# Twelve slots for x instead of eight, and scratch tiles that are reused in place

## The chip, the core and the metric

The kernel runs on one core of one Trainium2 chip. The metric is the device time of one execution in microseconds; lower is better. Each timed execution gives one number, and the median of several is quoted.

## The reference

The input x is 32 sequences of 512 tokens with 256 features. The output is x plus two branches, both fed by the layer norm `xn` of x:

```
h      = layer_norm(xn, gamma, beta)
keys   = h @ Wk.T + bk ;  values = h @ Wv.T + bv
kw     = exp((keys @ Wka.T + bka) / sqrt(256))
kw     = kw / cumsum(kw, axis=tokens)
attn   = cumsum(kw * keys, axis=tokens) * values
ffn    = mx_quantize_fp6(xn) @ mx_quantize_fp6(Wf).T + bf     # scales per 32 features
out    = x + attn + ffn
```

## The kernel before, in words

One **tile** is one whole sequence: 512 tokens, held as 128 partitions x 4 x 256 values (512 KB). The five engines run one stream each, written out by hand, and meet only in semaphores. A step n of an engine works on several tiles at once, because the work is pipelined over steps:

- **VectorE (DVE)**, in this order in a step: statistics of tile n+5 (`tile_stats`, L962, writes `bn`), running sum of the weights of tile n, first half (`sum_weights(0)`, L1021), `tile_mean_var` (L971), `finish(0)` (L1041: adds the result bank of tile n-2 into its place in `xs`), `sum_weights(1)`, `finish(1)`, `block_max` (L1046), `block_scale`, `attend(0)` (L1034), `pool_keys(0)` (L1026), `z_low(0)` (L952), `attend(1)`, `z_low(1)`, `pool_keys(1)`. In every fourth step there are also the small instructions of `radicand`, `halve` and `refine` for a group of four tiles (the `refine` instructions run over into the step behind).
- **TensorE (PE)**: `score(0)`, `key(0)`, `score(1)`, `turn_back(0)` (L458), `key(1)`, `turn_back(1)`, `value(0)`, `turn_z(0)`, `value(1)`, `turn_z(1)`, `feed(0)`, `feed(1)` (L430 to L438). `score(0)` of the next step waits for `z_low(1)` of this one (`zlo_done`); its first matmul is L418. `feed(0)` waits for the transposed tile `d_turned`.
- **ScalarE (ACT)**: `weight` (writes `w`), `take_keys` (writes `keys`), `log_sum` and `inv_sum` (write `w_sum_ln`, `w_sum_inv`), `normalise`, copies.
- **GpSimd (POOL)**: `quantise`, `weigh_keys` (`keys_w` = keys x w), `divide` (`pooled_in` = keys_w x w_sum_inv), `dequantise`, `d_low`.
- **SyncE (SP)** issues every DMA. In step n: wait for both `finish` of tile n-2, issue its store (L350), wait until that store has landed, issue the load of tile n+6 into the same slot (L355), then wait for `d_low` of tile n and issue the DMA transpose that makes `d_turned` (L328).

Steps 4 to 23 of the engines are a hardware loop of five turns with four steps each, in which slots (tile number modulo the ring) and semaphore values are computed in registers; the other steps are written out. Below, the four steps of a loop turn are called B, C, D and A in order of their number modulo 4 (0, 1, 2, 3): D is the step with `radicand` and `halve`, A the one that begins with the last of the `refine` instructions, and B the first of the loop's body.

Of the kernel before, what the change touches and what calls it, by code (L numbers as in the profile page):

```python
# [34 lines left out]
P = 128  # L35
# [14 lines left out]
ALU = mybir.AluOpType  # L50
ACT = mybir.ActivationFunctionType
AX_X = mybir.AxisListType.X

UNROLL = 4
X_RING = 8
Z_RING = 4
GROUP = 4
AHEAD = 5
# [2 lines left out]
def build(nc, x, wk, bk, wka, bka, wv, bv, gamma, beta, wf, bf, out):  # L61
# [14 lines left out]
    with ExitStack() as ctx:  # L76
        def sb(name, shape, dt=F32):
            return ctx.enter_context(nc.sbuf_tensor(name, shape, dt))
# [214 lines left out]
        def _(sp):  # L293
# [37 lines left out]
            def step(n, k):  # L331
                if runs(n, -2):
                    s = k - 2
                    place = xs[:, (n - 2) % X_RING]
                    result = out[n - 2].rearrange("(j p) d -> p j d", p=P)
                    more = not isinstance(n, int) or n + X_RING - 2 < B
                    finished, was_stored, was_loaded = 2 * (n - 2) + 2, 16 * ((n - 2) // UNROLL) + 16, 16 * ((n - 2) // UNROLL) + 32
                    if not isinstance(n, int):

                        for value in (finished, was_stored, was_loaded):  # L340
                            sp.compute_val(value)

                    if k == LAST:
                        sp.wait_ge(res_done, finished - 1)
                        sp.dma_start(result[:, :J // 2], place[:, :J // 2]).then_inc(stored[s % UNROLL], 16)
                        sp.wait_ge(res_done, finished)
                        sp.dma_start(result[:, J // 2:], place[:, J // 2:]).then_inc(stored[s % UNROLL], 16)
                        return
                    sp.wait_ge(res_done, finished)
                    sp.dma_start(result, place).then_inc(stored[s % UNROLL], 16)  # L350
                    if more:

                        sp.wait_ge(stored[s % UNROLL], was_stored)
                        sp.wait_ge(x_in[s % UNROLL], was_loaded)
                        sp.dma_start(place, x[n + X_RING - 2].rearrange("(j p) d -> p j d", p=P)).then_inc(x_in[s % UNROLL], 16)  # L355


            for n in range(LOOP0):
                step(n, n)
                turn_d(n, n)  # L360
            load_turns = (B - X_RING + 2 - LOOP0) // UNROLL
            with sp.Fori(0, load_turns) as turn:
                for k in range(UNROLL):
                    step(turn * UNROLL + (LOOP0 + k), LOOP0 + k)
                    turn_d(turn * UNROLL + (LOOP0 + k), LOOP0 + k)
            for n in range(LOOP0 + load_turns * UNROLL, LAST + 1):
                step(n, n)
                turn_d(n, n)
# [205 lines left out]
        def _(act):  # L574
# [14 lines left out]
            def step(n, k):  # L589
# [22 lines left out]
                def take_keys(h):  # L612
                    if runs(n, 0):
                        wait(act, key_done, 2 * n + 1 + h)
                        act.activation(keys[:, k % 2, h], G[2 * h + 1][:], ACT.Identity, bias=key_bias_col[:, h:h + 1],  # L615
                                       scale=key_scale[:, h:h + 1]).then_inc(keys_done, 1)

                def log_sum(h):
                    if runs(n, 0):
                        wait(act, sum_done, 2 * n + 1 + h)  # L620
                        act.activation(w_sum_ln[:, k % 2, h], w_sum[:, k % 2, h], ACT.Ln).then_inc(lns_done, 1)
# [124 lines left out]
        def _(pool):  # L746
# [37 lines left out]
            def step(n, k):  # L784
# [12 lines left out]
                def weigh_keys(h):  # L797
                    if runs(n, 0):
                        wait(pool, keys_done, 2 * n + 1 + h)
                        pool.tensor_tensor(keys_w[:, i, h], keys[:, i, h], w[:, i, h], ALU.mult).then_inc(kw_done, 1)  # L800

                def divide(h):
                    if runs(n, 0):
                        if h == 0 and k > 2:

                            wait(pool, q_done, n + 1)
                            wait(pool, dlo_done, n - 1)
                        wait(pool, kw_done, 2 * n + 1 + h)
                        wait(pool, inv_done, 2 * n + 1 + h)
                        wait(pool, pooled_done, 2 * (n - 2) + 1 + h)  # L810
                        pool.tensor_tensor(pooled_in[:, i, h], keys_w[:, i, h], w_sum_inv[:, i, h], ALU.mult).then_inc(pin_done, 1)  # L811

                def dequantise():
                    if runs(n, 0):
                        if k <= 2:
                            wait(pool, q_done, n + 1)
                            wait(pool, dlo_done, n - 1)
# [33 lines left out]
        def _(dve):  # L851
# [94 lines left out]
            def step(n, k):  # L946
# [69 lines left out]
                def sum_weights(h):  # L1016
                    if runs(n, 0):
                        if h == 0 and k > 2 and runs(n, AHEAD):
                            wait(dve, bn_done, J * (n + AHEAD + 1))
                        wait(dve, w_done, 2 * n + 1 + h)  # L1020
                        dve.tensor_tensor_scan(w_sum[:, k % 2, h], w[:, k % 2, h], zeros, 0.0, ALU.add, ALU.add).then_inc(sum_done, 1)  # L1021

                def pool_keys(h):
                    if runs(n, 0):
                        wait(dve, pin_done, 2 * n + 1 + h)
                        dve.tensor_tensor_scan(pooled[:, k % 2, h], pooled_in[:, k % 2, h], zeros, 0.0, ALU.add, ALU.add).then_inc(pooled_done, 1)  # L1026

                def attend(h):
                    if runs(n, -1):
# [198 lines left out]
```

## Time and profile before

| what | us |
|---|---|
| median of 3 timed runs | 464.72 (464.38 to 464.81) |
| the profiled execution's own time | 461.66 |
| its span in the trace | 459.8 |
| PE busy | 424.4 (92%) |
| DVE busy | 408.7 (89%) |
| POOL busy | 363.2 (79%) |
| ACT busy | 298.5 (65%) |

The span is the stretch from the first to the last instruction in the trace. Busy time is the sum over an engine's instructions; matmuls are pipelined, so a busy PE is not necessarily a PE at its peak. The times of the trace are from one execution, 3.06 us shorter than the median of the timed ones.

### The profile page before, as it was taken

How to read it: one execution, taken by the hardware profiler on the slowest of the kernel's cores; microseconds unless marked ns; L12 is line 12 of the kernel's file. 1: busy time of each engine (PE TensorE's matmuls, PEld its weight loads, DVE VectorE, ACT ScalarE, POOL GpSimd, SP SyncE). 2: the span in 40 equal slices, each digit the busy share in tenths (PEclk: the TensorE clock that was granted, in tenths of full speed). 3: DMA queues.
4: the chain of work that ended last, by engine and by line, in shares of the span. 5: the costliest groups of instructions: out<-in, count | busy, mean ns of one | idle time of the engine just before them, and what ended most of it. 6: DMA issues, size and time to landing. Idle time of an engine off the chain costs nothing.

```text
span 459.8 us, 8229 instructions
## 1 busy us (share of the span) xinstructions
PE 424.4 (92%) x2533; PEld 260.7 (57%) x2533; DVE 408.7 (89%) x831; ACT 298.5 (65%) x509; POOL 363.2 (79%) x249
## 2 busy tenths in 40 slices
PE   4785598999999999999999999999999999999985
PEld 2542364566566566666666556666566665666653
DVE  4899999998998999999999999999999998777771
ACT  3364376666677676667677767666767777766630
POOL 3589567898797888888788888898888888888960
PEclk9998799999999999999999999999999999999998
DMA  6902124554344544543444443554355443433323
GB/s 186 306 1 46 29 56 101 138 137 119 112 107 124 137 111 117 137 129 113 123 135 100 130 131 97 137 137 118 110 137 137 110 121 87 61 84 93 87 73 115
DMA packets 102996, 52.03 MB, mean 113 GB/s; under 512 B 68800, under 2 KB 102976, under 8 KB 102976
## 3 DMA queue, kind: packets, MB, share of 16 engines
q1 hardware_dynamic: 102976, 51.79, 42.3%
q8 instruction: 10, 0.16, 0.1%
q14 instruction: 10, 0.08, 0.1%
HBM read 18.22 MB, written 16.78 MB: 76 GB/s over the span
## 4 chain that ended last, share of the span: by engine, by line
DVE 39%; PE 37%; issue 11%; DMA 8%; DVEq 1%; SPq 1%; POOL 1%; ACT 0%; POOLq 0%
PE product L418 9%; PE product L420 8%; PE product L419 8%; DVE w_sum L1021 6%; DVE xs L1041 5%; DVE z_lo L952 5%; DVE zero_bank L1046 4%; DVE bn L962 4%; DVE pooled L1026 4%; DMA xs<-in_L_attn_hidden_states 3%; PE result_bank L458 3%; DMA result<-xs 3%; PE result_bank L438 2%; PE result_bank L436 2%; PE result_bank L437 2%
## 5 line engine op out<-in xcount | busy, mean ns | idle before, releaser
L418 PE MATMUL product<-z_hi,w_hi 128*128 128x512 f16 x384 | 146.9, 383 | 13.6 <-DVE attn L1034 6.7
L419 PE MATMUL product<-z_lo,w_hi 128*128 128x512 f16 x384 | 146.7, 382 | 0.0
L420 PE MATMUL product<-z_hi,w_lo 128*128 128x512 f16 x384 | 146.7, 382 | 0.0
L811 POOL TENSOR_TENSOR pooled_in<-keys_w,w_sum_inv 128x512 f32<-128x512 f32 x64 | 81.5, 1274 | 39.8 <-ACT w_sum_inv L627 34.3
L609 ACT ACTIVATE w<-product,att_bias,att_scale 128x512 f32<-128x512 f32 x64 | 49.7, 777 | 87.1 <-PE product L420 86.4
L800 POOL TENSOR_TENSOR keys_w<-keys,w 128x512 f32<-128x512 f32 x64 | 81.4, 1271 | 16.8 <-ACT keys L615 16.7
L1021 DVE TENSOR_TENSOR_SCAN w_sum<-w,zero_bank 128x512 f32<-128x512 f32 x64 | 77.7, 1214 | 6.9 <-ACT w L609 5.5
L1026 DVE TENSOR_TENSOR_SCAN pooled<-pooled_in,zero_bank 128x512 f32<-128x512 f32 x64 | 75.9, 1188 | 2.0 <-POOL pooled_in L811 2.0
L823 POOL TENSOR_TENSOR d_parts<-xd,d_parts 128x1024 f16<-128x1024 f32 x32 | 68.2, 2130 | 7.8 <-ACT d_parts L576 7.8
L438 PE MATMUL result_bank<-w_lo,d_turned 128*128 128x256 f16 x256 | 71.1, 278 | 0.0
L436 PE MATMUL result_bank<-w_hi,d_turned 128*128 128x256 f16 x256 | 71.1, 278 | 0.0
L437 PE MATMUL result_bank<-w_hi,d_turned 128*128 128x256 f16 x256 | 71.0, 277 | 0.0
L418 PEld LDWEIGHTS product<-z_hi,w_hi 128*128 128x128 f16 x384 | 37.7, 98 | 52.9 <-issue 11.4
L636 ACT ACTIVATE z<-xs,z_bias,rs 128x256 f32 (+1 forms) x120 | 64.6, 587 | 2.6 <-DVE z_bias L1009 2.6
L794 POOL TENSOR_TENSOR q<-z,q_mul 128x1024 fp8e4<-128x1024 f32 x32 | 61.3, 1915 | 4.4 <-DVE q_back L1063 4.4
L420 PEld LDWEIGHTS product<-z_hi,w_lo 128*128 128x128 f16 x384 | 37.8, 98 | 46.1 <-issue 1.4
L1041 DVE SCALAR_TENSOR_TENSOR xs<-result_bank,row_dn,xs 128x512 f32 (+1 forms) x64 | 46.8, 734 | 18.2 <-PE result_bank L458 18.1
L818 POOL TENSOR_TENSOR xd<-q,q_back 128x1024 f32<-128x1024 fp8e4 x32 | 61.2, 1912 | 0.2
L962 DVE BATCH_NORM_STATS2 bn<-xs 128x6 f32 (+1 forms) x128 | 44.5, 412 | 15.1 <-DMA xs<-in_L_attn_hidden_states 14.1
L419 PEld LDWEIGHTS product<-z_lo,w_hi 128*128 128x128 f16 x384 | 37.8, 98 | 32.0 <-issue 0.8
L615 ACT ACTIVATE keys<-product,key_bias_col,key_scale 128x512 f32<-128x512 f32 x64 | 48.7, 762 | 0.5 <-PE product L420 0.5
L1034 DVE SCALAR_TENSOR_TENSOR attn<-product,val_bias,pooled 128x512 f32<-128x512 f32 x64 | 47.7, 747 | 1.1 <-PE product L420 0.5
(99 smaller groups left out, 598.6 us busy)
## 6 DMA issues: line engine op xcount, KB each, us to landing
xs<-in_L_attn_hidden_states SPq DMA_DIRECT2D x32, 512.0 KB, 3.4
result<-xs SPq DMA_DIRECT2D x31, 512.0 KB, 3.0
d_turned<-d_parts SPq DMA_TRANSPOSE x32, 4.3
result<-xs SPq DMA_DIRECT2D x2, 256.0 KB, 2.2
wka_nat<-in_L_attn_Wka SPq DMA_DIRECT2D x1, 256.0 KB, 2.6
w_nat<-in_L_attn_Wk SPq DMA_DIRECT2D x1, 256.0 KB, 3.0
w_nat<-in_L_ffn_weight SPq DMA_DIRECT2D x1, 256.0 KB, 5.2
w_nat<-in_L_attn_Wv SPq DMA_DIRECT2D x1, 256.0 KB, 5.4
```

The costliest lines, as they stand in the source:

```text
L418: pe.matmul(bank[:], w_hi[m][:, f, rows], hi[:, f, :], start=(f == 0), stop=False)
L419: pe.matmul(bank[:], w_hi[m][:, f, rows], lo[:, f, :], start=False, stop=False)
L420: last = pe.matmul(bank[:], w_lo[m][:, f, rows], hi[:, f, :], start=False, stop=(f == H - 1))
L436: pe.matmul(part, turned[:, 0, j, f], w_hi[FFN][:, f, :], start=False, stop=False)
L437: pe.matmul(part, turned[:, 1, j, f], w_hi[FFN][:, f, :], start=False, stop=False)
L438: last = pe.matmul(part, turned[:, 0, j, f], w_lo[FFN][:, f, :], start=False, stop=False)
L800: pool.tensor_tensor(keys_w[:, i, h], keys[:, i, h], w[:, i, h], ALU.mult).then_inc(kw_done, 1)
L811: pool.tensor_tensor(pooled_in[:, i, h], keys_w[:, i, h], w_sum_inv[:, i, h], ALU.mult).then_inc(pin_done, 1)
L823: pool.tensor_tensor(d_parts[:, i, 1], xd[:, i], d_parts[:, i, 0], ALU.subtract).then_inc(dlo_done, 1)
L1021: dve.tensor_tensor_scan(w_sum[:, k % 2, h], w[:, k % 2, h], zeros, 0.0, ALU.add, ALU.add).then_inc(sum_done, 1)
L1026: dve.tensor_tensor_scan(pooled[:, k % 2, h], pooled_in[:, k % 2, h], zeros, 0.0, ALU.add, ALU.add).then_inc(pooled_done, 1)
L1041: dve.scalar_tensor_tensor(here, F[pair][:], row_dn[:, FFN, 0:1], here, ALU.mult, ALU.add).then_inc(res_done, 1)
```

## The change

`X_RING` goes from 8 to 12. The load of a tile no longer goes into the slot whose store was issued just before: in step n, SP first issues the load of tile n+9 into the slot of tile n-3 (`load_next`), then the store of tile n-2 (`store`), then the transpose. The first eight loads are as before, and the loads of tiles 8 to 11 are issued at the heads of steps 0 to 2.

Three tiles `w_sum`, `w_sum_ln`, `w_sum_inv` become one, `sums`, on which the running sum, its logarithm and its reciprocal follow each other in place; `keys_w` and `pooled_in` disappear, and the products are written back into `keys`. Waits follow: `sum_weights` now waits for `pin_done` of tile n-2 (in place of `inv_sum`), and `take_keys` for `pooled_done` of tile n-2 (in place of `divide`). The waits of `divide(0)` for `q_done` and `dlo_done` go to `dequantise`.

```diff
-X_RING = 8
+X_RING = 12
-        w_sum = sb("w_sum", [P, 2, H, S])
-        w_sum_ln = sb("w_sum_ln", [P, 2, H, S])
-        w_sum_inv = sb("w_sum_inv", [P, 2, H, S])
+        sums = sb("sums", [P, 2, H, S])
-        keys_w = sb("keys_w", [P, 2, H, S])
-        pooled_in = sb("pooled_in", [P, 2, H, S])
...
-            for n in range(1, X_RING):
+            for n in range(1, 8):
...
                     sp.wait_ge(res_done, finished)
-                    sp.dma_start(result, place).then_inc(stored[s % UNROLL], 16)
-                    if more:
-                        sp.wait_ge(stored[s % UNROLL], was_stored)
-                        sp.wait_ge(x_in[s % UNROLL], was_loaded)
-                        sp.dma_start(place, x[n + X_RING - 2].rearrange("(j p) d -> p j d", p=P)).then_inc(x_in[s % UNROLL], 16)
+                    sp.dma_start(result, place).then_inc(stored[(k - 2) % UNROLL], 16)
+
+            def load_next(n, k):
+                if isinstance(n, int) and (n < 0 or n + X_RING - 3 >= B):
+                    return
+                if k < 3:
+                    for m in ((8,), (9,), (10, 11))[k]:
+                        sp.wait_ge(x_in[m % UNROLL], 16 * (m // UNROLL))
+                        load(m, m, m % UNROLL)
+                    return
+                s = (k - 3) % UNROLL
+                was_stored, was_loaded = 16 * ((n - 3) // UNROLL) + 16, 16 * ((n - 3) // UNROLL) + 48
...
+                sp.wait_ge(stored[s], was_stored)
+                sp.wait_ge(x_in[s], was_loaded)
+                sp.dma_start(xs[:, (n - 3) % X_RING], x[n + X_RING - 3].rearrange("(j p) d -> p j d", p=P)).then_inc(x_in[s], 16)
+
+            def step(n, k):
+                load_next(n, k)
+                store(n, k)
+                turn_d(n, k)
...
                         wait(act, key_done, 2 * n + 1 + h)
+                        wait(act, pooled_done, 2 * (n - 2) + 1 + h)
...
-                        wait(act, pin_done, 2 * (n - 2) + 1 + h)
-                        act.activation(w_sum_inv[:, k % 2, h], w_sum_ln[:, k % 2, h], ACT.Exp, scale=-1.0).then_inc(inv_done, 1)
+                        act.activation(sums[:, k % 2, h], sums[:, k % 2, h], ACT.Exp, scale=-1.0).then_inc(inv_done, 1)
...
-                        pool.tensor_tensor(keys_w[:, i, h], keys[:, i, h], w[:, i, h], ALU.mult).then_inc(kw_done, 1)
+                        pool.tensor_tensor(keys[:, i, h], keys[:, i, h], w[:, i, h], ALU.mult).then_inc(kw_done, 1)
...
-                        if h == 0 and k > 2:
-                            wait(pool, q_done, n + 1)
-                            wait(pool, dlo_done, n - 1)
...
-                        wait(pool, pooled_done, 2 * (n - 2) + 1 + h)
-                        pool.tensor_tensor(pooled_in[:, i, h], keys_w[:, i, h], w_sum_inv[:, i, h], ALU.mult).then_inc(pin_done, 1)
+                        pool.tensor_tensor(keys[:, i, h], keys[:, i, h], sums[:, i, h], ALU.mult).then_inc(pin_done, 1)
...
                         wait(dve, w_done, 2 * n + 1 + h)
-                        dve.tensor_tensor_scan(w_sum[:, k % 2, h], w[:, k % 2, h], zeros, 0.0, ALU.add, ALU.add).then_inc(sum_done, 1)
+                        wait(dve, pin_done, 2 * (n - 2) + 1 + h)
+                        dve.tensor_tensor_scan(sums[:, k % 2, h], w[:, k % 2, h], zeros, 0.0, ALU.add, ALU.add).then_inc(sum_done, 1)
```

## Rows read from the trace of the kernel before

**Rows 1.** Stretches: length, then busy us (instructions) of PE, PEld, DVE, ACT, POOL.

```profile
189.32:240.72 51.40, 50.81 (x313) 31.45 (x313) 48.45 (x98) 36.80 (x62) 43.55 (x29) 1.00 0.46 124
388.20:438.50 50.30, 50.30 (x314) 31.60 (x313) 40.96 (x57) 35.01 (x58) 43.51 (x29) 1.00 0.38 85
```

**Rows 2.** Timeline of PE, first matmul of steps: start, length, engine, line, [idle before, releaser].

```profile
110.65 0.39 PE L418 MATMUL product<-z_hi,w_hi 128*128 128x512 f16 x1
124.56 0.39 PE L418 MATMUL product<-z_hi,w_hi 128*128 128x512 f16 x1 [0.64 <-DVE z_lo L952]
137.50 0.39 PE L418 MATMUL product<-z_hi,w_hi 128*128 128x512 f16 x1 [0.20 <-DVE z_lo L952]
150.79 0.39 PE L418 MATMUL product<-z_hi,w_hi 128*128 128x512 f16 x1 [0.50 <-DVE z_lo L952]
...
189.32 0.39 PE L418 MATMUL product<-z_hi,w_hi 128*128 128x512 f16 x1 [0.20 <-DVE z_lo L952]
202.19 0.39 PE L418 MATMUL product<-z_hi,w_hi 128*128 128x512 f16 x1
214.78 0.39 PE L418 MATMUL product<-z_hi,w_hi 128*128 128x512 f16 x1
227.78 0.39 PE L418 MATMUL product<-z_hi,w_hi 128*128 128x512 f16 x1 [0.25 <-DVE z_lo L952]
240.72 0.39 PE L418 MATMUL product<-z_hi,w_hi 128*128 128x512 f16 x1 [0.20 <-DVE z_lo L952]
```

**Rows 3.** Timeline of DVE from 189 to 234: `tile_stats` and `finish(0)`.

```profile
191.00 1.41 DVE L962 BATCH_NORM_STATS2 bn<-xs 128x6 f32 x4 [0.69 <-DMA xs<-in_L_attn_hidden_states]
194.03 0.75 DVE L1041 SCALAR_TENSOR_TENSOR xs<-result_bank,row_dn,xs 128x512 f32 x1
...
206.90 0.75 DVE L1041 SCALAR_TENSOR_TENSOR xs<-result_bank,row_dn,xs 128x512 f32 x1 [0.61 <-PE result_bank L458]
...
216.32 1.41 DVE L962 BATCH_NORM_STATS2 bn<-xs 128x6 f32 x4 [0.47 <-DMA xs<-in_L_attn_hidden_states]
219.49 0.75 DVE L1041 SCALAR_TENSOR_TENSOR xs<-result_bank,row_dn,xs 128x512 f32 x1 [0.23 <-PE result_bank L458]
...
229.93 1.41 DVE L962 BATCH_NORM_STATS2 bn<-xs 128x6 f32 x4 [0.16 <-issue]
232.78 0.72 DVE L1041 SCALAR_TENSOR_TENSOR xs<-result_bank,row_dn,xs 128x512 f32 x1
```

**Rows 4.** Timeline of DVE: `tile_stats` of steps 6 and 8.

```profile
113.46 1.41 DVE L962 BATCH_NORM_STATS2 bn<-xs 128x6 f32 x4 [1.74 <-DMA xs<-in_L_attn_hidden_states]
...
139.72 1.40 DVE L962 BATCH_NORM_STATS2 bn<-xs 128x6 f32 x4 [1.23 <-DMA xs<-in_L_attn_hidden_states]
```

**Rows 5.** Waits of the whole trace: total us, times, longest.

```profile
DVE bn L962 <- DMA xs<-in_L_attn_hidden_states: 14.1, 17, 5.5
```

**Rows 6.** Timeline of SP's DMA issues.

```profile
178.58 2.03 SPq L328 DMA_TRANSPOSE d_turned<-d_parts  x1
...
445.96 1.75 SPq L328 DMA_TRANSPOSE d_turned<-d_parts  x1
447.76 1.13 SPq L350 DMA_DIRECT2D result<-xs  x1
```

**Rows 7.** Issue to landing of the transpose issued at 445.96 (line L328).

```profile
DMA to landing us min/median/max: 4.3/4.3/4.3
```

**Rows 8.** Issue to landing of all loads of line L355.

```profile
DMA to landing us min/median/max: 3.3/3.3/4.6
```

**Rows 9.** Timeline of PE: first matmul of `feed(0)` in step 11.

```profile
185.91 0.38 PE L430 MATMUL result_bank<-bias_rows,ones 128*128 128x512 bf16 x1
```

**Rows 10.** DVE's sequencer, by line: duration ns min/median/max.

```profile
L271 DVEq EVENT_SEMAPHORE  x128: 21/21/50, 8.7 to 445.9; - x128
L271 DVEq FUSED_REGOPS  x90: 46/55/106, 86.8 to 339.5; - x90
...
L1041 DVEq FUSED_REGOPS  x40: 57/86/114, 89.7 to 336.8; - x40
```

More of the change, by code:

```diff
@@ L329, in turn_d, with store @@
                                            d_parts[:, i].rearrange("p a j d -> p (a j d)")).then_inc(d_in[i], 16)
-            def step(n, k):
+            def store(n, k):
                 if runs(n, -2):
-                    s = k - 2
                     place = xs[:, (n - 2) % X_RING]
                     result = out[n - 2].rearrange("(j p) d -> p j d", p=P)
-                    more = not isinstance(n, int) or n + X_RING - 2 < B
-                    finished, was_stored, was_loaded = 2 * (n - 2) + 2, 16 * ((n - 2) // UNROLL) + 16, 16 * ((n - 2) // UNROLL) + 32
+                    finished = 2 * (n - 2) + 2
@@ L338, in step @@
                     if not isinstance(n, int):
-                        for value in (finished, was_stored, was_loaded):
-                            sp.compute_val(value)
+                        sp.compute_val(finished)
                     if k == LAST:
                         sp.wait_ge(res_done, finished - 1)
-                        sp.dma_start(result[:, :J // 2], place[:, :J // 2]).then_inc(stored[s % UNROLL], 16)
+                        sp.dma_start(result[:, :J // 2], place[:, :J // 2]).then_inc(stored[(k - 2) % UNROLL], 16)
@@ new lines, in load_next @@
+            def load_next(n, k):
[8 more added lines that the diff above has]
+                was_stored, was_loaded = 16 * ((n - 3) // UNROLL) + 16, 16 * ((n - 3) // UNROLL) + 48
+                if not isinstance(n, int):
+                    for value in (was_stored, was_loaded):
+                        sp.compute_val(value)
+                sp.wait_ge(stored[s], was_stored)
+                sp.wait_ge(x_in[s], was_loaded)
+                sp.dma_start(xs[:, (n - 3) % X_RING], x[n + X_RING - 3].rearrange("(j p) d -> p j d", p=P)).then_inc(x_in[s], 16)
@@ L620, in log_sum @@
                         wait(act, sum_done, 2 * n + 1 + h)
-                        act.activation(w_sum_ln[:, k % 2, h], w_sum[:, k % 2, h], ACT.Ln).then_inc(lns_done, 1)
+                        act.activation(sums[:, k % 2, h], sums[:, k % 2, h], ACT.Ln).then_inc(lns_done, 1)
                 def inv_sum(h):
@@ L799, in weigh_keys @@
                         wait(pool, keys_done, 2 * n + 1 + h)
-                        pool.tensor_tensor(keys_w[:, i, h], keys[:, i, h], w[:, i, h], ALU.mult).then_inc(kw_done, 1)
+                        pool.tensor_tensor(keys[:, i, h], keys[:, i, h], w[:, i, h], ALU.mult).then_inc(kw_done, 1)
                 def divide(h):
                     if runs(n, 0):
-                        if h == 0 and k > 2:
-                            wait(pool, q_done, n + 1)
-                            wait(pool, dlo_done, n - 1)
                         wait(pool, kw_done, 2 * n + 1 + h)
                         wait(pool, inv_done, 2 * n + 1 + h)
-                        wait(pool, pooled_done, 2 * (n - 2) + 1 + h)
-                        pool.tensor_tensor(pooled_in[:, i, h], keys_w[:, i, h], w_sum_inv[:, i, h], ALU.mult).then_inc(pin_done, 1)
+                        pool.tensor_tensor(keys[:, i, h], keys[:, i, h], sums[:, i, h], ALU.mult).then_inc(pin_done, 1)
                 def dequantise():
                     if runs(n, 0):
-                        if k <= 2:
-                            wait(pool, q_done, n + 1)
-                            wait(pool, dlo_done, n - 1)
+                        made, read = n + 1, n - 1
+                        if not isinstance(n, int):
+                            for value in (made, read):
+                                pool.compute_val(value)
+                        pool.wait_ge(s_id, 2)
+                        wait(pool, q_done, made)
+                        wait(pool, dlo_done, read)
                         pool.tensor_tensor(blocks(xd[:, i]), blocks(q8[:, i]), per_block(q_back[:, i]), ALU.mult).then_inc(xd_done, 1)
@@ L1025, in pool_keys @@
                         wait(dve, pin_done, 2 * n + 1 + h)
-                        dve.tensor_tensor_scan(pooled[:, k % 2, h], pooled_in[:, k % 2, h], zeros, 0.0, ALU.add, ALU.add).then_inc(pooled_done, 1)
+                        dve.tensor_tensor_scan(pooled[:, k % 2, h], keys[:, k % 2, h], zeros, 0.0, ALU.add, ALU.add).then_inc(pooled_done, 1)
                 def attend(h):
```

7 lines of the change are left out of this document (2 added, 5 removed).

## The prediction, made before the changed kernel was run

> **What bounds the kernel now.** I read the busy times by stretch first, then the list of waits, then the timelines of PE, DVE and SP step by step. Four loop steps take 51.40 us, of which PE is busy 50.81 and DVE 48.45 [rows 1]. Four late steps with neither loads nor statistics take 50.30, and PE is busy for all of it: that is PE's floor, 12.575 a step. So a loop turn is 1.10 us above the floor, and the question is which of that a waited-for load causes.
>
> The list of waits names a load as the releaser of 14.1 us of DVE idle time, in 17 places, 5.5 in the longest [rows 5]. This is the number that the change goes at, but it only counts where nothing else would have made DVE wait just behind it.
>
> The starts of the steps [rows 2] give their lengths: B 202.19 - 189.32 = 12.87, C 214.78 - 202.19 = 12.59, D 227.78 - 214.78 = 13.00, A 240.72 - 227.78 = 12.94; together 51.40. Only C is at the floor. Wherever the start row names a releaser for PE's gap, it is DVE's `z_lo`, never a DMA. So what counts is when DVE gets to `z_low(1)`.
>
> Behind `finish(0)` DVE runs on with no wait to `z_low(1)`. When does `finish(0)` start? In B 194.03 - 189.32 = 4.71 after PE's step began, in C 206.90 - 202.19 = 4.71, in D 219.49 - 214.78 = 4.71, in A 232.78 - 227.78 = 5.00 [rows 2, 3]. The same 4.71 three times is PE's time: `score(0)`, `key(0)`, `score(1)` and `turn_back(0)` have to be done before the bank can be read. In C and D the rows say so: DVE waited for the load ahead of the statistics (0.47 in D) and then still waited for `turn_back` (0.61 and 0.23). In B the load cost 0.69 ahead of the statistics, yet `finish(0)` came at 4.71 all the same: DVE was free just as PE was. In A the statistics waited for no load ("issue" 0.16), and DVE is behind by itself, from the small instructions of the group of four. Thus in the settled turn **the load wait stands in the place of a wait for PE**, and the 1.10 us above the floor is DVE's own run from `finish(0)` to `z_low(1)` and its extra work in D and A.
>
> **The change part by part.**
>
> *Loads four slots further ahead.* In the settled turns (the third to fifth) the waits of 0.69, 0.17 and 0.47 go, and DVE waits as long for `turn_back(0)`: gain 0. Where it is not so is in the two long steps. Step 6 (a D) took 124.56 - 110.65 = 13.91 against 13.00, step 8 (a B) 150.79 - 137.50 = 13.29 against 12.87 [rows 2]; their statistics waited 1.74 and 1.23 for the load [rows 4], more than the slack of some 0.7 behind them. The excess is 0.91 + 0.42 = **1.33 us**, and with tile n+5 loaded four steps ahead it goes. In the steps written out ahead of the loop no statistics from tile 4 to 8 waits at all, and the longest wait, 5.5, is for tile 0 at the very start, whose load stays where it is: 0. Behind the loop the steps are at or near the floor: 0. Bounds for this part: from 0 (the same long steps come from something else) to the whole 1.10 of every turn (first rival).
>
> *The load beside the transpose.* SP now issues the load of tile n+9 right behind the previous tile's transpose, no longer behind a store. Issued at 178.58, the transpose takes 4.3 us and lands at 182.9; `feed(0)` reads it at 185.91, 3.0 us later [rows 6, 7, 9]. If the load took all the DMA engines first, for its 3.3 us [rows 8], the tile would land at 186.2, 0.3 late, once a turn and part of it inside the 0.25 that PE idles at the next start anyway: 5 x 0.3 = 1.5 us at most. The nearest row is the end of the kernel: a store issued at 447.76, right behind the transpose of 445.96, and that transpose still landed after 4.3 [rows 6, 7]. I take 0. The load itself has four steps to land. The store now goes out without one behind it, and its slot is needed only a step later.
>
> *Loads 8 to 11 early.* They go out at the heads of steps 0 to 2, each behind loads that have landed; the first fills a stretch in which SP only waits for the first `d_low`. Nobody waits for them in return: 0. If load 9 held up the first transpose by its 3.3, PE would still be waiting there for DVE, whose work sets the pace up to step 2.
>
> *In place.* The sum, log and reciprocal, and the two products, are the same instructions with the same shapes on the same engines. No row has these four forms in place, but they all run on ACT and POOL; DVE's scans still read one tile and write another. POOL is idle for 51.40 - 43.55 = 7.85 us of a turn and ACT for 14.6 [rows 1], so its 16 in-place products of a turn could each take up to 0.49 longer before POOL is the bound, and a shorter one gives nothing. I take 0. The new waits reach back two tiles: `pin_done` and `pooled_done` of tile n-2 are set a whole step before they are asked for, since DVE itself consumed both in the step before. They can't stall. Behind `sum_weights` stand all of DVE's later instructions, so what they cost as instructions matters. One wait that has long been met is 21 ns in DVE's sequencer, a register computation 55 [rows 10]. `sum_weights(1)` is fetched while `finish(0)` executes for 0.7 us, which covers 0.08. `sum_weights(0)` is uncovered only in A, where DVE is the bound. Low bound 0, high bound 0.08 in each of 20 loop steps = 1.5 us; I take **+0.1** (0.02 in each A, for 5 turns). The remainder by 12 is the same register computation as the one by 8, 86 ns ahead of `finish` [rows 10]: 0.
>
> The Trainium skill (Perfetto Trace Analysis, Identifying Dependency Chains) says that an instruction with several waits may get wait instructions of their own put ahead of it; by that alone DVE would get two more in a step. At 21 ns, 20 steps and nothing hidden this would be 0.8 us.
>
> *POOL and ACT.* ACT gets and loses one wait a half, POOL loses three in a step and moves two. Neither sets the end: POOL is busy 43.55 of 51.40 and ACT 36.80 [rows 1]. 0.
>
> **The sum.** -1.33 + 0.1 = -1.2 against the profiled 461.66, so 460.4 there. The timed runs lie 3.06 higher; the same difference on their median gives 464.72 - 1.2 = **463.5**.
>
> **The rivals.**
>
> 1. *The load wait is the bound of every turn.* Then each turn falls to 50.30. The five turns last from step 4 to step 24; the settled ones give 3 x 1.10 and the first two 1.10 + 0.91 and 1.10 + 0.42: 6.8 us, 457.9. For it: the chain that ended last goes through store, load and statistics once a turn. Against it: the three equal 4.71, with a wait for PE right behind the wait for the load [rows 3]. The Trainium skill (Perfetto Trace Analysis, Optimization Strategy) has it that the same gap repeated over a stretch can mean too few buffers; the gaps repeat here from turn to turn, but they end with `z_lo`. Chance 0.07.
>
> 2. *The timed runs have longer round trips.* In B DVE was free no more than a few hundredths ahead of PE. If the 3.06 us between the median and the profiled execution come from slower stores and loads, they fall on B and, past 0.23 and 0.61, on D and C, and the change takes them all back: 1.2 + 3.06 = 4.3, 460.4. Nothing in the trace speaks against it, and only the unexplained difference for it. Half of it would be 462.0. Chance 0.18.
>
> 3. *The gain is not there.* The two long steps are the first passes through a loop body. If what was late in them was the sequencers and not the load, they stay long: 464.7 to 464.9. Against it: the rows name the load as the releaser. Or the DVE sequencer's costs take 0.5 to 1 back. Chance 0.2.
>
> 4. *Slower: DVE's sequencer.* From `finish(0)` to `z_low(1)` nothing is covered by PE in B, D and A. If the added wait with its register computation came uncovered there twice a step at 0.021 + 0.055 = 0.076 each, it would be 0.152 x 20 = 3.0 us, less the 1.33: 466.4. It decides from 0.113 us a step (1.33 + 0.93 over 20). Against it: the pitch of instructions of 0.6 us and more leaves the sequencer idle. Chance 0.12, at 465.7 to 466.4.
>
> **How the numbers follow.** A measurement of this kernel can tell 0.2%, 0.93 us. My forecast has 0.43, with a range of its own of 463.0 to 464.2. Of its 0.43, 0.33 is beyond 0.93; with the rivals 1 and 2 faster gets 0.58. The same: 0.10 + 0.20 = 0.30. Slower 0.12. The range from 460.3 to 465.0 leaves out rival 1 (0.07) and most of rival 4 (0.10).
>
> **What would show it.** In the changed trace: no wait of L962 for a load from tile 8 on; in its place in B a wait of `finish` for L458 of about 0.6, and longer ones in C and D; `finish(0)` still 4.71 after the first L418; steps B 12.87, C 12.59, D 13.00, A 12.94 in the last three turns; steps 6 and 8 at 13.0 and 12.9; transposes landing in 4.3. If D and A are shorter, I have the wrong cause for them; if all four are longer, it is the sequencer; a wait of L430 for `d_turned` in the loop would be the load beside the transpose.

## The result and the profile after

The changed kernel takes 462.11 us (median of 4 runs, 461.35 to 462.86) against 464.76 (4 runs, 464.38 to 464.92): ratio 0.9944, 95% interval 0.9925 to 0.9963, so 2.6 us shorter with an interval of 1.7 to 3.5. In a second series it was 461.35 (11 runs) against 463.2 (23 runs), ratio 0.9954 (0.9933 to 0.9975), 2.1 us. The forecast was 463.5, a gain of 1.2; 462.11 lies inside its wide range (460.3 to 465.0) and below the 463.0 to 464.2 that it gave to its own mechanism.

The first profiled execution of the changed kernel is longer than the one of the kernel before, 461.1 against 459.8 us of span, although the kernel is faster. Totals of one trace don't settle anything here; it has to be taken apart by steps. Four loop steps of the changed kernel, with columns as in [rows 1]:

```profile
190.31:241.71 51.40, 50.81 (x312) 31.45 (x313) 48.14 (x98) 36.81 (x62) 43.54 (x29) 1.00 0.46 122
```

The settled turn takes 51.40, what it took before. The first matmuls of its steps (the line is now L424) answer to [rows 2]:

```profile
112.98 0.39 PE L424 MATMUL product<-z_hi,w_hi 128*128 128x512 f16 x1
125.98 0.39 PE L424 MATMUL product<-z_hi,w_hi 128*128 128x512 f16 x1 [0.26 <-DVE z_lo L957]
138.91 0.39 PE L424 MATMUL product<-z_hi,w_hi 128*128 128x512 f16 x1 [0.19 <-DVE z_lo L957]
151.78 0.39 PE L424 MATMUL product<-z_hi,w_hi 128*128 128x512 f16 x1
...
190.31 0.39 PE L424 MATMUL product<-z_hi,w_hi 128*128 128x512 f16 x1 [0.20 <-DVE z_lo L957]
203.18 0.39 PE L424 MATMUL product<-z_hi,w_hi 128*128 128x512 f16 x1
215.77 0.39 PE L424 MATMUL product<-z_hi,w_hi 128*128 128x512 f16 x1
228.77 0.39 PE L424 MATMUL product<-z_hi,w_hi 128*128 128x512 f16 x1 [0.26 <-DVE z_lo L957]
241.71 0.39 PE L424 MATMUL product<-z_hi,w_hi 128*128 128x512 f16 x1 [0.20 <-DVE z_lo L957]
...
357.01 0.38 PE L424 MATMUL product<-z_hi,w_hi 128*128 128x512 f16 x1
369.90 0.39 PE L424 MATMUL product<-z_hi,w_hi 128*128 128x512 f16 x1 [0.17 <-DVE z_lo L957]
```

B 12.87, C 12.59, D 13.00, A 12.94: not one of the four has moved. The two long steps are gone: step 6 takes 13.00 (13.91 before) and step 8 12.87 (13.29). And something new: step 25, behind the loop, takes 12.89, where the kernel before has 368.57 - 356.00 = 12.57:

```profile
356.00 0.38 PE L418 MATMUL product<-z_hi,w_hi 128*128 128x512 f16 x1
...
368.57 0.38 PE L418 MATMUL product<-z_hi,w_hi 128*128 128x512 f16 x1
```

On DVE, in the same turn, `tile_stats` (L967) and `finish(0)` (L1047) answer to [rows 3]:

```profile
191.21 1.38 DVE L967 BATCH_NORM_STATS2 bn<-xs 128x6 f32 x4
...
195.02 0.75 DVE L1047 SCALAR_TENSOR_TENSOR xs<-result_bank,row_dn,xs 128x512 f32 x1 [0.68 <-PE result_bank L464]
...
207.88 0.75 DVE L1047 SCALAR_TENSOR_TENSOR xs<-result_bank,row_dn,xs 128x512 f32 x1 [0.76 <-PE result_bank L464]
...
220.48 0.75 DVE L1047 SCALAR_TENSOR_TENSOR xs<-result_bank,row_dn,xs 128x512 f32 x1 [0.81 <-PE result_bank L464]
...
230.93 1.41 DVE L967 BATCH_NORM_STATS2 bn<-xs 128x6 f32 x4 [0.16 <-issue]
...
233.77 0.72 DVE L1047 SCALAR_TENSOR_TENSOR xs<-result_bank,row_dn,xs 128x512 f32 x1
```

No statistics wait for a load. In B the 0.69 has turned into 0.68 of waiting for `turn_back` in front of `finish(0)`, which starts at 195.02 - 190.31 = 4.71 as before; C and D are at 4.70 and 4.71, A at 5.00. In the waits of the whole trace, the wait for loads of [rows 5] has fallen from 14.1 us in 17 places to one of 7.0, for tile 0, and the wait for PE in front of `finish` has grown from 18.1 us in 19 places to 25.8 in 24:

```profile
DVE xs L1047 <- PE result_bank L464: 25.8, 24, 7.6
...
DVE bn L967 <- DMA xs<-in_L_attn_hidden_states: 7.0, 1, 7.0
```

### The profile page after: what moved, and what is told of

Read it like the earlier page. It is cut to its first block and busy times, and to the rows that moved or that the text cites. A ratio compares the mean times of both kernels' runs of the same rounds, so it can differ in the third digit from the quotient of the medians.

```text
span 461.1 us, 8221 instructions
## 1 busy us (share of the span) xinstructions
PE 425.4 (92%) x2533; PEld 262.0 (57%) x2533; DVE 406.4 (88%) x831; ACT 298.4 (65%) x509; POOL 363.2 (79%) x249
## 5 line engine op out<-in xcount | busy, mean ns | idle before, releaser
L424 PE MATMUL product<-z_hi,w_hi 128*128 128x512 f16 x384 | 148.3, 386 | 13.1 <-DVE attn L1040 7.4
L812 POOL TENSOR_TENSOR keys<-keys,sums 128x512 f32<-128x512 f32 x64 | 81.4, 1272 | 34.6 <-ACT sums L633 32.1
L806 POOL TENSOR_TENSOR keys<-keys,w 128x512 f32<-128x512 f32 x64 | 81.4, 1271 | 20.3 <-ACT keys L622 20.2
L1027 DVE TENSOR_TENSOR_SCAN sums<-w,zero_bank 128x512 f32<-128x512 f32 x64 | 77.7, 1214 | 8.0 <-ACT w L615 6.7
L1032 DVE TENSOR_TENSOR_SCAN pooled<-keys,zero_bank 128x512 f32<-128x512 f32 x64 | 75.9, 1188 | 1.9 <-POOL keys L812 1.9
L1047 DVE SCALAR_TENSOR_TENSOR xs<-result_bank,row_dn,xs 128x512 f32 (+1 forms) x64 | 46.9, 735 | 25.8 <-PE result_bank L464 25.8
L424 PEld LDWEIGHTS product<-z_hi,w_hi 128*128 128x128 f16 x384 | 38.0, 99 | 52.3 <-issue 14.1
L967 DVE BATCH_NORM_STATS2 bn<-xs 128x6 f32 (+1 forms) x128 | 44.1, 409 | 7.8 <-DMA xs<-in_L_attn_hidden_states 7.0
```

What stands on the lines that cost most here:

```text
L424: pe.matmul(bank[:], w_hi[m][:, f, rows], hi[:, f, :], start=(f == 0), stop=False)
L806: pool.tensor_tensor(keys[:, i, h], keys[:, i, h], w[:, i, h], ALU.mult).then_inc(kw_done, 1)
L812: pool.tensor_tensor(keys[:, i, h], keys[:, i, h], sums[:, i, h], ALU.mult).then_inc(pin_done, 1)
L1027: dve.tensor_tensor_scan(sums[:, k % 2, h], w[:, k % 2, h], zeros, 0.0, ALU.add, ALU.add).then_inc(sum_done, 1)
L1032: dve.tensor_tensor_scan(pooled[:, k % 2, h], keys[:, k % 2, h], zeros, 0.0, ALU.add, ALU.add).then_inc(pooled_done, 1)
```

## The experiments

Two theories were set against each other. **L**, the prediction's: only the two long steps of the loop were waiting for a load, and the settled turns hide it. **T**: the timed runs have longer store and load round trips than the profiled execution, which fall on every turn and which the change takes back; it would give the 2.65 us that L does not. Both say the same of the changed kernel's loop; they differ in what the settled turns of the kernel before do. Rivals for the rest are named with each experiment.

Four traces of the kernel before and three of the changed one can be cut at the same places. All numbers below are differences between starts of steps (first matmul), in us; the last transpose is counted from the start of step 31 to its issue, and "end" is from there to the end of the span, which is given to 0.1 (so an end is good to 0.05).

| trace | up to step 4 | turn 1 | turn 2 | turns 3 to 5 | steps 24 to 30 | to last transpose | end | span |
|---|---|---|---|---|---|---|---|---|
| before | 85.19 | 52.31 | 51.82 | 154.11 | 88.35 | 14.18 | 13.84 | 459.8 |
| before_look | 87.11 | 52.43 | 52.15 | 154.10 | 88.35 | 14.18 | 14.98 | 463.3 |
| before_look2 | 87.56 | 52.15 | 52.39 | 154.37 | 88.36 | 14.16 | 13.91 | 462.9 |
| before_look3 | 87.58 | 52.40 | 52.29 | 154.24 | 88.37 | 14.17 | 12.25 | 461.3 |
| inplace_only | 86.89 | 52.20 | 52.29 | 154.10 | 88.70 | 14.07 | 13.95 | 462.2 |
| after | 87.52 | 51.39 | 51.40 | 154.12 | 88.70 | 14.07 | 13.90 | 461.1 |
| after_again | 86.06 | 51.39 | 51.39 | 154.09 | 88.69 | 14.08 | 13.90 | 459.6 |
| after_look | 87.14 | 51.40 | 51.40 | 154.11 | 88.69 | 14.07 | 13.79 | 460.6 |
| ring9_only | 86.70 | 51.39 | 51.39 | 154.10 | 88.36 | 14.17 | 13.89 | 460.0 |
| extra_waits | 85.90 | 51.40 | 51.40 | 154.10 | 88.36 | 14.08 | 12.16 | 457.4 |
| load_first | 86.33 | 51.39 | 51.40 | 154.10 | 88.69 | 14.06 | 12.23 | 458.2 |
| small_moved | 86.32 | 50.76 | 50.77 | 152.20 | 88.32 | 14.07 | 13.56 | 456.0 |
| best | 86.15 | 50.55 | 50.55 | 151.57 | 87.98 | 14.17 | 13.93 | 454.9 |
| load_gated | 89.08 | 54.58 | 56.12 | 167.35 | 91.26 | 14.19 | 13.92 | 486.5 |

The middle carries the change. In the changed kernel it repeats to a few hundredths; in the kernel before it does so only from step 24 on, and its turns 1 and 2 vary by 0.3 and 0.6, turns 3 to 5 by 0.27. Start and end vary by 2 to 3 us between executions of the kernel before, whatever the change does.

**The changed kernel again** (`after_again`), without an edit.

> The changed kernel once more, beside the others on one chip. Theory L (load waits, two long steps only): 1.3 us shorter than the kernel before, whatever else moves is the start of the kernel, before its first loop step. Theory T (timed runs have longer store and load round trips, which fall on every turn of the kernel before): 2.5 to 3 us shorter with the same clock in both kernels.

Ratio 0.9954 (0.9933 to 0.9975), 2.1 us shorter: between the two theories, with both inside the interval (1.2 to 3.1). The loop is 51.39, 51.39, 154.09 again, which both theories allow; only traces of the kernel before can tell them apart.

**The kernel before, three more traces** (`before_look`, `before_look2`, `before_look3`), without an edit.

> The kernel before itself, traced once more. Theory L: settled turns of 51.4 us as in the first trace; steps 6 and 8 are above their pattern of 13.00 and 12.87 again, by an amount that varies from execution to execution, 1 to 3 us together. Theory T: the third to fifth turn differ between the two traces by tenths of a us each.

> The kernel before, a third trace, to see how far its parts vary between executions: step 6 at 13.8 to 14.1, step 8 at 13.2 to 13.8 with the load behind step 5's store landing after 4.5 to 4.7 us again; third to fifth turn 51.4 within 0.02; the start (up to step 2) and the stretch behind the last transpose differ by up to 2 us with the granted clock.

> The kernel before, a fourth trace, with the same expectation as for the third: steps 6 and 8 together 1.3 to 2 us above 13.00 + 12.87, and nothing else in the loop that varies.

Steps 6 and 8 were long in all of them. In the second trace they take 14.04 and 13.63, an excess of 1.80; over the four traces it is 1.33, 1.80, 1.75 and 1.89. So the execution that the prediction was read from had the smallest of four. Against the last two expectations, the third and fourth trace also had settled turns longer than 51.40, by 0.27 and 0.13 over three turns. It was mainly B that grew: 12.96 and 12.99 in the third trace, 12.97 and 12.89 in the fourth, where it was 12.87 before. The loads of the settled turns took 3.5 us there in the median, and 3.3 in the other two traces. The second trace speaks against theory T: its execution took 465.13 us, more than the median of every series of timed runs (463.1 to 465.0), and its settled turns are 154.10, as in the first. What made it longer than the first is the start (1.92), the two long steps (0.47) and the end (1.1).

Why steps 6 and 8 and no others? The DMA traffic of the first trace while step 6's load was under way (108.6 to 113.4), and while the store was that step 8's load waits for (132 to 136): queues with packets, MB and share, then the issues with KB and us to landing.

```profile
q8 instruction: 1, 0.02, 1.4%
issues: line engine op xcount, KB each, median us to landing
xs<-in_L_attn_hidden_states SPq DMA_DIRECT2D x1, 512.0 KB, 4.6
```

```profile
q8 instruction: 1, 0.02, 1.5%
q14 instruction: 1, 0.01, 0.6%
issues: line engine op xcount, KB each, median us to landing
result<-xs SPq DMA_DIRECT2D x1, 512.0 KB, 3.3
```

A packet of instructions went through the same DMA engines each time. The load landed after 4.6 in place of the 3.3 of [rows 8], the store after 3.3 in place of 3.0. All five traces with the old order of loads have the packets in these two places (the kernel before four times, `inplace_only`): the load of step 5 took 4.6, 4.7, 4.4, 4.7 and 4.5, the store of step 7 3.3, 3.7, 3.6, 3.5 and 3.6. In none of them does an instruction packet run between 142 and 350, that is, in the settled turns. So the packets come with the first pass through the loop's body and not with the later ones. In `load_gated`, below, the packet near step 5 started 0.7 us before the load was issued, and that load landed after 3.4. In the three traces of the changed kernel the second packet runs beside the store of step 7 too, and the store takes 5.2, 4.8 and 4.6, but no load waits for that store at once. Not each packet costs as much: one of half the size beside the load of step 6 left it at 3.4 to 3.6. Of step 8's excess a part is also that SP issued its store some 0.3 us later than in the same step of the later turns. No run moves a packet and nothing else, so that it is the cause is argued from these coincidences, not shown.

**Only the shared buffers** (`inplace_only`): the changed kernel with 8 slots and SP's stream as in the kernel before (store, wait until it has landed, load into the same slot):

```diff
-X_RING = 12
+X_RING = 8
```

> The sums, logarithms, reciprocals and products in place and the new waits, but 8 slots and the loads behind the newest store as before. Theory L and theory T: no difference from the kernel before, within 0.3 us; loop steps of 12.87, 12.59, 13.00 and 12.94 with the same load waits ahead of the statistics (0.69 in B). Rival (the shared buffers or the moved waits gave the part of 2.65 us that the two long steps do not): 1.3 us shorter.

463.15 against 463.2, ratio 0.999 (0.9972 to 1.0008): no gain. Both long steps are there:

```profile
112.34 0.39 PE L414 MATMUL product<-z_hi,w_hi 128*128 128x512 f16 x1
126.15 0.39 PE L414 MATMUL product<-z_hi,w_hi 128*128 128x512 f16 x1 [0.64 <-DVE z_lo L947]
139.09 0.39 PE L414 MATMUL product<-z_hi,w_hi 128*128 128x512 f16 x1 [0.20 <-DVE z_lo L947]
152.86 0.39 PE L414 MATMUL product<-z_hi,w_hi 128*128 128x512 f16 x1 [0.50 <-DVE z_lo L947]
```

13.81 and 13.77. The buffers do not give the gain. They do bring the 12.89 of step 25 (88.70 in the table against 88.35) and take 0.1 off the stretch to the last transpose (14.07 against 14.18).

**Only the loads, with 9 slots** (`ring9_only`): the kernel before, with `load_next` at the head of step n for tile n+6:

```diff
-X_RING = 8
+X_RING = 9
+            def load_next(n, k):
...
+                sp.wait_ge(stored[s], was_stored)
+                sp.wait_ge(x_in[(k + X_RING - 3) % UNROLL], was_loaded)
```

> Only the loads change, and with 9 slots in place of 12: tile n+6 is loaded, as before, but at the head of step n into the slot of tile n-3, so that no load waits for the newest store. Separate buffers as before. Both theories: the whole gain of the change, 1.3 us by theory L and 2.65 by theory T, since it is not the lead of four more tiles but the missing wait for the store that frees the statistics. If the lead itself is needed: less than half of the gain, and load waits ahead of the statistics stay in the trace.

461.14, ratio 0.9943 (0.9921 to 0.9966): all of the gain. The steps are those of the changed kernel, 13.00 for step 6 (125.15 - 112.15) and 12.87 for step 8 (150.96 - 138.09), and so are its turns in the table.

One slot more is enough: it lets the load of tile n+6 go out before the store of tile n-2, and the three tiles of further lead, and the shared buffers that make room for them, add nothing.

**The load held back** (`load_gated`), in the kernel before:

```diff
                     if more:
+                        sp.wait_ge(attn_done, 2 * n)
                         sp.wait_ge(stored[s % UNROLL], was_stored)
```

> The kernel before, with each load held back until both halves of attend of that step are done, so that it is issued 1.3 to 1.9 us later (at about 188.7 in place of 187.38, 201.6 in place of 199.91). Theory L gives by the slack behind each wait: B + 1.25, C + 0.9, D + 0.8, A + 0.85, so a settled turn of 55.2 in place of 51.4, and about 20 to 23 us in all. If a late load could not lengthen a step because something else is the bound everywhere: below 2 us in all. If there were no slack, the turn would grow by the whole delays, 6 us or more.

488.85 against 463.12, 25.7 us more. The starts of the steps, and the statistics behind the gated loads of the first two:

```profile
199.78 0.39 PE L419 MATMUL product<-z_hi,w_hi 128*128 128x512 f16 x1 [0.32 <-DVE z_lo L953]
213.85 0.39 PE L419 MATMUL product<-z_hi,w_hi 128*128 128x512 f16 x1 [0.50 <-DVE z_lo L953]
227.68 0.39 PE L419 MATMUL product<-z_hi,w_hi 128*128 128x512 f16 x1 [0.23 <-DVE z_lo L953]
241.81 0.39 PE L419 MATMUL product<-z_hi,w_hi 128*128 128x512 f16 x1 [0.65 <-DVE z_lo L953]
255.65 0.39 PE L419 MATMUL product<-z_hi,w_hi 128*128 128x512 f16 x1 [0.33 <-DVE z_lo L953]
```

```profile
202.78 1.41 DVE L963 BATCH_NORM_STATS2 bn<-xs 128x6 f32 x4 [2.01 <-DMA xs<-in_L_attn_hidden_states]
216.98 1.41 DVE L963 BATCH_NORM_STATS2 bn<-xs 128x6 f32 x4 [2.14 <-DMA xs<-in_L_attn_hidden_states]
```

The 25.7 us are more than the 20 to 23 expected: by the table 19.4 lie in the loop, 2.9 in steps 24 to 30 and 2.2 in the start, against the mean of the kernel before. B 14.07, C 13.83, D 14.13, A 13.84: more by 1.20, 1.24, 1.13 and 0.90, where the slack read from [rows 3] gave 1.25, 0.9, 0.8 and 0.85. A turn is 55.87 in place of 55.2. A wait for a load of 0.7 costs nothing in B, and one of 2.01 costs 1.20; in C 2.14 cost 1.24 and in D 1.95 cost 1.13 (its row is not shown). The first 0.8 to 0.9 us of such a wait are free in these three, and what is beyond is paid in full. The kernel before shows the same edge by itself: in B, waits of 0.69 and 0.74 cost nothing, 0.90 (in `before_look2`) cost 0.09 and 0.93 cost 0.12.

**Small instructions into the new idle time** (`small_moved`), in the changed kernel:

```diff
-                    else:
+                    elif k % GROUP != 3:
                         tile_mean_var()
+                    if k > 2:
+                        radicand(0)
+                        radicand(1)
+                        halve()
                     finish(0)
...
                     z_low(0)
-                    radicand(0)
-                    radicand(1)
-                    halve()
                     attend(1)
...
                     pool_keys(1)
+                    if k > 2 and k % GROUP == 3:
+                        tile_mean_var()
```

> The changed kernel with small VectorE instructions moved into its new idle time: in D the three of radicand and halve go ahead of finish(0), where it waits 0.81 us for PE, and in A the four of tile_mean_var go behind pool_keys(1). Theory L (D and A are bound by VectorE's run from finish(0) to z_low(1) and by its late start in A): D 13.00 to about 12.6, A 12.94 to about 12.65, so 0.7 us a turn and 3.5 to 4.5 us in all. If another engine or the clock sets D and A, they stay as they are and the time is within 0.5 us of the changed kernel's.

457.09, ratio to the kernel before 0.9865 (0.9837 to 0.9892), 4.3 us below the changed kernel in the same series:

```profile
187.85 0.39 PE L424 MATMUL product<-z_hi,w_hi 128*128 128x512 f16 x1
200.71 0.39 PE L424 MATMUL product<-z_hi,w_hi 128*128 128x512 f16 x1
213.30 0.39 PE L424 MATMUL product<-z_hi,w_hi 128*128 128x512 f16 x1
225.90 0.39 PE L424 MATMUL product<-z_hi,w_hi 128*128 128x512 f16 x1
238.60 0.39 PE L424 MATMUL product<-z_hi,w_hi 128*128 128x512 f16 x1
```

D 12.60, A 12.70, B 12.86 and C 12.59 as they were. It was VectorE's run from `finish(0)` to `z_low(1)` that held D, and its late start that held A. By the table the loop and steps 24 to 30 are 3.55 shorter; the rest of the 4.3 is within the scatter of starts and ends. Whether the moves needed the change was not tried. By the rows of the kernel before, an estimate: A's `finish(0)` waited for nothing there either, so its 0.24 a turn did not need it, and D's three instructions take 0.40 (225.97 to 226.37) where 0.23 of waiting for PE was there already [rows 3], so some 0.2 a turn used the new room.

**Four more waits ahead of each running sum** (`extra_waits`), in the changed kernel:

```diff
                         wait(dve, pin_done, 2 * (n - 2) + 1 + h)
+                        wait(dve, kw_done, 2 * (n - 2) + 1 + h)
+                        wait(dve, inv_done, 2 * (n - 2) + 1 + h)
+                        wait(dve, keys_done, 2 * (n - 2) + 1 + h)
+                        wait(dve, att_done, 2 * (n - 2) + 1 + h)
```

> The changed kernel with four more waits ahead of each of the two running sums (on counts that were reached a step before), to price the wait that the change put there. My part of the sum (covered by finish(0) and by the wait for PE, except in A): A + 0.1 to 0.2, the other steps unchanged, 0.5 to 1 us in all. Rival (DVE's sequencer is uncovered on the way to z_low(1)): four waits of 0.02 to 0.05 in each of the steps B, D and A, and some in C, 0.1 to 0.2 a step, 3 to 6 us in all.

460.81 against 463.12, ratio 0.9948 (0.9926 to 0.997), as for the changed kernel. The loop is 51.40, 51.40 and 154.10: eight more waits a step cost nothing, not even in A. In DVE's sequencer they are four more instructions a step, since one can hold more than one wait: 279 in place of 159 in all. And step 25 is back at 12.57:

```profile
355.37 0.38 PE L424 MATMUL product<-z_hi,w_hi 128*128 128x512 f16 x1
367.94 0.38 PE L424 MATMUL product<-z_hi,w_hi 128*128 128x512 f16 x1
```

So the 0.32 of step 25 is no cost of the waits: it is there in all six traces with the changed buffers and without the added waits, and leaves when more instructions are put in. In the changed kernel (`after_again`) and then in `ring9_only` the place is the same pair, the small `block_scale` instruction and `attend(0)` behind it:

```profile
363.83 0.20 DVE L1061 TENSOR_SCALAR zero_bank<-zero_bank 128x32 f32<-128x32 f32 x1
364.32 0.75 DVE L1040 SCALAR_TENSOR_TENSOR attn<-product,val_bias,pooled 128x512 f32<-128x512 f32 x1 [0.28 <-issue]
```

```profile
364.49 0.20 DVE L1065 TENSOR_SCALAR zero_bank<-zero_bank 128x32 f32<-128x32 f32 x1
364.60 0.75 DVE L1044 SCALAR_TENSOR_TENSOR attn<-product,val_bias,pooled 128x512 f32<-128x512 f32 x1
```

0.49 between the two starts against 0.11, and the profile has "issue" for it: no semaphore was missing, DVE's instruction was. A supply of instructions that hiccups at one place of the program would fit; it was not tried by itself. The same pair has a smaller gap of this kind in B, the first step of the loop's body, in both kernels: 198.72 to 199.01 in the changed one, where C has 211.57 to 211.68. That is 0.18 of the 0.28 by which B is longer than C.

**The load ahead of the transpose** (`load_first`), in the changed kernel:

```diff
                     sp.wait_ge(dlo_done, ready)
                     wait(sp, ffn_done, read)
+                    if k >= 3:
+                        load_next(n, k)
                     sp.dma_start_transpose(d_turned[:, i].rearrange("p a j h t -> p (a j h) t"),
...
             def step(n, k):
-                load_next(n, k)
+                if k < 3:
+                    load_next(n, k)
                 store(n, k)
```

> The changed kernel with the load of tile n+9 issued right ahead of the transpose of step n in place of right behind the one of step n-1, to see how much room the transpose has. By my bound the load takes the DMA engines for up to 3.3 us first, the transpose lands after 7.2 to 7.6 in place of 4.3, and feed(0) in A waits 0.3 at most once a turn: 0 to 1.5 us in all. If the transposes interleave with a load at no cost, they land after 4.3 to 5 and the time is the changed kernel's. If the room is smaller than I read it, each step waits, 1 us or more a step, 20 us or more in all.

462.07 against 465.03 (12 runs of the kernel before in this series), ratio 0.9944 (0.9918 to 0.997), as for the changed kernel. In the last three turns the transposes land after 5.2 in place of 4.3; first `load_first`, then the changed kernel:

```profile
DMA to landing us min/median/max: 5.1/5.2/5.4
```

```profile
DMA to landing us min/median/max: 4.3/4.3/4.4
```

Counted from its own issue, a load issued first costs the transpose 0.9, not the 3.3 of my bound, and 3.0 were free. The transpose is also issued 0.7 to 1.0 later, behind the load, and in A it lands 1.1 before `feed(0)` where the changed kernel has 2.9. None of PE's waits in the loop is for `d_turned`.

**The changed kernel, a third trace** (`after_look`), without an edit.

> The changed kernel, a third trace: steps 6 and 8 at 13.00 and 12.87 as in the two before it, the step of 12.89 behind the loop again, and start and end that vary with the granted clock as much as the kernel before's do. If the start or the end were shorter by the change, all three traces of it would lie below all of the kernel before's there.

51.40, 51.40 and 154.11, step 25 at 12.90. Neither start nor end is shorter: up to step 4 the changed kernel has 87.52, 86.06 and 87.14, the kernel before 85.19 to 87.58.

**A better version** (`best`): 9 slots and separate buffers, the moves of `small_moved`, and

```diff
                     pool_keys(0)
-                    block_scale(2)
                     z_low(0)
                     attend(1)
                     z_low(1)
+                    block_scale(2)
```

> 9 slots and separate buffers, with the small instructions moved as in small_moved, and block_scale(2) behind z_low(1). D at 12.58 to 12.60 and A at 12.6; B falls from 12.87 to about 12.79 as one small instruction (0.08) leaves the way from finish(0) to z_low(1); the step of 12.89 behind the loop that the in-place kernels have is absent. In all 0.5 to 1 us shorter than small_moved, so some 7 us below the kernel before. If the 0.28 of the late step comes back at another place, it is the program's length that makes it and not the buffers.

455.15, ratio 0.9817 (0.9775 to 0.986), 8.0 us below the kernel before in that series and the shortest of all.

```profile
187.25 0.39 PE L428 MATMUL product<-z_hi,w_hi 128*128 128x512 f16 x1
200.02 0.39 PE L428 MATMUL product<-z_hi,w_hi 128*128 128x512 f16 x1
212.60 0.38 PE L428 MATMUL product<-z_hi,w_hi 128*128 128x512 f16 x1
225.17 0.38 PE L428 MATMUL product<-z_hi,w_hi 128*128 128x512 f16 x1
237.79 0.39 PE L428 MATMUL product<-z_hi,w_hi 128*128 128x512 f16 x1
```

B 12.77, C 12.58, D 12.57, A 12.62: a turn of 50.54, 0.24 above PE's floor of 50.30. The seven steps behind the loop are at the floor (87.98 / 7 = 12.57 a step).

## Why the prediction came out as it did

*That the load wait stands in the place of a wait for PE: right.* In the settled turns 0.69 of waiting for the load became 0.68 of waiting for `turn_back`, all four step lengths are the same to 0.01, and the first rival's fall to 50.30 did not happen. `load_gated` measures the same slack from the other side, and `small_moved` shows what does bind D and A. The Trainium skill (Perfetto Trace Analysis, Optimization Strategy) says that the same gap repeated can mean too few buffers; here the gaps repeat and it is not that: four more slots left them as they were, and moving seven small instructions took them away in D and nearly in A (12.60 and 12.70, the floor 12.57).

*-1.33 for the two long steps: right in kind, too small.* The term came from one execution, and that one had the smallest excess of four: 1.33 against 1.80, 1.75 and 1.89. From the table, turn 1 and 2 together are 104.48 before (mean of four) and 102.79 after (mean of three), 1.69 us.

*0 for the settled turns: right in the first trace, not in all.* B had a tenth of slack or less, and in two of four executions, whose loads took 3.5 in place of 3.3, that was used up: turns 3 to 5 are 0.27 and 0.13 longer there. In the mean this is 0.10. That is the second rival's mechanism, and a thirtieth of the size that it was given there (0.10 against 3.06).

*+0.1 for the waits in A: wrong in both place and cause.* The change put 31 more wait instructions into DVE's sequencer, about one a step and not two (159 against 128), and no register computation (90 in both), and A takes 12.94 as before; even many more cost nothing (`extra_waits`). What the buffers cost is 0.34 in steps 24 to 30, of which 0.32 in step 25, at an "issue" gap in front of `attend(0)`, and they give 0.1 back before the last transpose.

*0 for the load beside the transpose: right.* With the load behind it the transpose lands after 4.3 as before. It is the load that takes longer, 4.0 to 4.2 in place of 3.3 in the settled turns, and it has four steps to land. A load issued right behind a transpose was not what the prediction's nearest row showed (a store behind one), but it came out the same; even a load ahead of the transpose costs 0.9 where 3.0 are free.

*The sum.* By the traces -1.69 - 0.10 + 0.34 - 0.10 = -1.55 us between step 4 and the last transpose; forecast were -1.2, measured -2.6 (1.7 to 3.5) in the first series and -2.1 (1.2 to 3.1) in the second. 1.55 lies in the second interval and 0.15 outside the first. So the direction and the mechanism were right and the size was not: the sum came to less than half of what the first series measured, and to some three quarters of what the traces show. That 462.11 lies in the stated range is owed to its width: it reached down to rival 2, half of which gave 462.0, and the traces show only 0.10 of what rival 2 stands for. What is left over 1.55, 0.5 to 1.1 us, is open. It could be chance in the starts and ends, which vary by up to 2.4 and 2.7 us between traces of the kernel before, or long steps that are longer on average than in four traces. A shorter start or end by the change is not to be seen: up to step 4 the means are 86.86 before and 86.91 after.

*The difference of 3.06 between the timed runs and the profiled execution* was carried over as a constant. It was mostly the luck of one execution: against the mean of the four traces its start is 1.67 earlier (85.19, the earliest of all in the table) and its middle 0.46 shorter, 2.1 of the 3.06. The rest is open; the timed runs of the kernel before range over 461.5 to 465.3 in the second series.

## What to carry to other kernels

A wait that the profile names costs what is left when the next wait behind it is taken into account: measure the time from the other engine's start of the step to the instruction that needs both (here three times 4.71), and if it is the same with and without the wait, removing the wait gives nothing but room. Then look at what the other engine waits for behind it: moving seven small instructions out of the way gave 4.3 us here, more than the change itself, and by the estimate above most of it could perhaps be had without the change. And read a term that rests on a rare event, two long steps out of the loop's 20 here, from more than one execution.

## What the runs showed of the hardware that I had not expected

- One packet of instructions (0.02 MB) on the DMA engines goes with a 512 KB load that lands after 4.4 to 4.7 us in place of 3.3, five times of five. There are none of them in the settled turns.
- Eight waits a step that were long met, in four more instructions of DVE's sequencer, moved no step of the loop by more than 0.01 us.
- One "issue" gap of 0.28 us in front of `attend(0)` in step 25 came with the changed buffers and went when more instructions were added.
- The end of the kernel depends on TensorE's clock behind its wait for the last transpose, and the wait alone does not tell it. `before_look` and `extra_waits`, from the first feed matmul on: length, busy us of PE, PEld, DVE, ACT, POOL, and the granted clock third from the end. In one the clock was granted at 0.55 of full speed in the mean, so most of the stretch ran at the lower level of 1.2 GHz, and it took 6.50; in the other it was 1.00, all at 2.4 GHz, and 3.60. PE had idled for 3.17 and 3.08 before, and for 3.06 to 3.18 in all the other traces:

```profile
452.50:459.00 6.50, 6.37 (x31) 4.39 (x32) 0.00 (x0) 0.00 (x0) 0.00 (x0) 0.55 0.15 51
```

```profile
449.40:453.00 3.60, 3.45 (x30) 2.95 (x31) 0.00 (x0) 0.00 (x0) 0.00 (x0) 1.00 0.27 93
```
